# SiLU table load behind the last fp8 rounding, two gating products on VectorE, matmuls ahead of two transposes

## The chip, the cores and the metric

The kernel runs on all eight cores of one Trainium2 chip, each core working on its own 64 positions of four samples. The time is the device time of one execution in microseconds, that of the slowest core. The median before is 99.3 us (three runs, 98.8 to 100.03).

## The reference, cut to what matters

```python
# part 1: x + fp8(layernorm(x)) @ fp8(ctx) + mask          (ctx is 512x512 for each of 4 samples)
x_dq, w_dq = quant_dequant_e4m3(layernorm(x)), quant_dequant_e4m3(ctx)   # one amax over the whole tensor each
x = x + einsum('bmk,bkn->bmn', x_dq, w_dq) + mask
# part 2: a gated linear attention layer, which runs over the four samples as its sequence
h = silu(h_prev * conv_w[:, 0] + h * conv_w[:, 1])       # h = layernorm(x)
q, k, v, g = silu(h @ Wq), h @ Wk, h @ Wv, h @ Wg        # 16 heads
# rotary q, k; routing to one of 2 slots by the sign of a per-head logit; causal weights over earlier samples
o = (weights * dot(q, k)) @ v
o = (o - mean(o)) / sqrt(var(o) + 1e-5)                  # per head
x = x + (silu(g) * o) @ Wout
```

## The kernel before

Each core reads all of x (for the tensor-wide maximum) and the whole context, rounds its own rows and the context to fp8 parts, and multiplies. Its own rows are two tiles of 128 rows: tile t holds samples 2t and 2t+1, 64 positions each. The second part works by sample, l = 0 to 3, with q, k, v and g for sample l held as 128 partitions (the two halves of the heads) by 256 columns.

Every engine has its program written out by hand, in the order in which the calls stand at the end of its block, and the engines wait for each other by counting semaphores. Nothing reorders it. Five engines matter here:

- **ScalarE (ACT).** `ctx_z_round(l)` (L278) rounds one sample's context to fp8. `conv(t)` (L314) copies a transposed tile out of PSUM with a scale, `conv_silu(t)` (L321) makes `y` from it. `take_gate(l)` (L346) makes `sg = silu(g)`, `square_o(l)` (L350) squares `o`, `take_z(l)` (L354) copies transposed `z` out of PSUM. SiLU is in another function table than the identity with saturation that rounds to fp8, so the compiler puts a table load ahead of the first use after a change. At the start a throwaway SiLU (L224) and a throwaway identity (L225) load both tables once.
- **VectorE (DVE).** `conv(t)` (L526) adds the earlier sample's tap; for tile 0 it is four instructions, and the first half is posted after two. Behind `conv(0)` stand two `ctx_c_round` (L489). In the tail, `weigh(l)` (L593, 599, 601, 602) makes `o`, `variance(l)` (L608) sums its squares by head, `gate(l)` (L615) multiplies the gated output `og` by the head's root into `z`, `finish(t)` (L624) adds the residual.
- **GpSimd (POOL).** `gated(l)` (L733) makes `og = o * sg`, and `head_roots(l)` (L727, L728) makes one over the standard deviation by a power. Their order at the end is gated(2), head_roots(2), gated(3), head_roots(3).
- **TensorE (PE).** `attend(t, part)` (L809) multiplies the fp8 parts, `project` (L827) makes q and k (`Wqk`), v and g from `y`, `turn_z(l)` (L858) transposes z with two matmuls, `project_out(t)` (L871) multiplies by `Wo`: 16 matmuls for tile 0, 32 of half the width for tile 1. `keep_warm(n)` (L762) issues n matmuls of 128x512 bf16 on an identity; their result is read by nobody. `project_qk(0)` stands ahead of `attend(1, "c")`, which needs both last `ctx_c_round`; behind it stand project_qk(1), project_v(0) and the transposes of tile 1.
- **SyncE (SP)** issues the loads, and one store for each call of `finish`.

Of the kernel before, what the change touches and what calls it, by code (L numbers as in the profile page):

```python
# [11 lines left out]
def xattn_ffn_kernel(nc: bass.Bass, x, ctx, mask, w_qk, w_v, w_v_turned, w_g, w_o, c_consts, out):  # L12
# [7 lines left out]
    ACT = mybir.ActivationFunctionType  # L20
# [22 lines left out]
    with ExitStack() as es:  # L43
# [19 lines left out]
        half, mhalf = sb("half", [P, 1]), sb("mhalf", [P, HALF_H])  # L63
        silu_warm, table_warm = sb("silu_warm", [P, 1]), sb("table_warm", [P, 4], fp8)
# [145 lines left out]
        def _(act):  # L210
# [10 lines left out]

            act.wait_ge(s_const, 1)

            nc.scalar.activation(silu_warm[:, :], mhalf[:, 0:1], ACT.Silu)  # L224
            nc.scalar.activation(table_warm[:, 0:1], mhalf[:, 0:1], ACT.Identity, scale=mhalf[:, 0:1], saturate=True)  # L225


# [48 lines left out]
            def ctx_z_round(l):  # L276

                nc.scalar.activation(ctx_z[:, l, :], craw[:, l, :], ACT.Identity, scale=sc[:, 0:1],  # L278
                                     saturate=True).then_inc(s_ctx_z, 1)
# [26 lines left out]
            act.wait_ge(s_xqs, 1)  # L306
            scale_late()
            ctx_z_round(3)

            def conv(t):  # L310

# [72 lines left out]
        def _(dve):  # L384
# [203 lines left out]
            def weigh(l):  # L588

                n = l + 1  # L590
                room = weighed[:, (0, 0, 0, L - 1)[l]:, :]
                out = o[:, 0:1, :] if l == 0 else room[:, 0:n, :]
                ins = nc.vector.tensor_tensor(out.rearrange("p m (h d) -> p m h d", d=HDV),  # L593
                                              v[:, 0:n, 0:HALF_V].rearrange("p m (h d) -> p m h d", d=HDV),
                                              coef[:, pairs(l), :].unsqueeze(3).broadcast_to([P, n, HALF_H, HDV]), ALU.mult)
                if l:
                    link(ins)
                    if l == 2:
                        link(nc.vector.tensor_tensor(room[:, 0, :], room[:, 0, :], room[:, 2, :], ALU.add))
                    elif l == 3:  # L600
                        link(nc.vector.tensor_tensor(room[:, 0:2, :], room[:, 0:2, :], room[:, 2:4, :], ALU.add))
                    ins = nc.vector.tensor_tensor(o[:, l, :], room[:, 0, :], room[:, 1, :], ALU.add)
                ins.then_inc(s_o, 1)

            def variance(l):

                dve.wait_ge(s_osq, l + 1)
                nc.vector.tensor_reduce(hvar[:, l, :], osq[:, l, :].rearrange("p (h d) -> p h d", d=HDV), AX,  # L608
                                        ALU.add).then_inc(s_hvar, 1)

            def gate(l):

                dve.wait_ge(s_og, l + 1)
                dve.wait_ge(s_hroot, l + 1)
                nc.vector.tensor_tensor(z[:, l, :].rearrange("p (h d) -> p h d", d=HDV),  # L615
                                        og[:, l, :].rearrange("p (h d) -> p h d", d=HDV),
                                        hroot[:, l, :].unsqueeze(2).broadcast_to([P, HALF_H, HDV]), ALU.mult).then_inc(s_z, 1)
# [39 lines left out]
            gate(0)  # L657
            gate(1)
            variance(2)
            weigh(3)  # L660
            variance(3)
            gate(2)
            gate(3)
            finish(0)
            finish(1)
# [2 lines left out]
        def _(pool):  # L668
# [61 lines left out]
            def gated(l):  # L730
                pool.wait_ge(s_ge, l + 1)
                pool.wait_ge(s_o, l + 1)
                nc.gpsimd.tensor_tensor(og[:, l, :], o[:, l, :], sg[:, l, :], ALU.mult).then_inc(s_og, 1)  # L733
# [6 lines left out]
            gated(0)  # L740
            head_roots(1)
            gated(1)
            gated(2)
            head_roots(2)
            gated(3)
            head_roots(3)

        @block.tensor
        def _(pe):
# [102 lines left out]
            def turn_z(l):  # L852

                pe.wait_ge(s_z, l + 1)
                pe.wait_ge(*((s_qe, 4), (s_cv, 4), (s_ve, 3), (s_ve, 4))[l])
                dst = ps_z[l]
                for j in range(2):
                    ins = nc.tensor.transpose(dst[:, j * P:(j + 1) * P], z[:, l, j * P:(j + 1) * P], ident)  # L858
                ins.then_inc(s_Z, 1)

            def project_out(t):

                pe.wait_ge(s_wo, 16)
                pe.wait_ge(s_ze, 2 * t + 2)
                width = D // (t + 1)
                for part in range(t + 1):
                    if t == 1:
                        pe.wait_ge(s_ge, part + 2)
                    for b in range(K):
                        for l in range(2 * t, 2 * t + 2):  # L870
                            ins = nc.tensor.matmul(ps_out[t][part][side(l), 0:width],  # L871
                                                   zT[:, l, b % 2, b // 2 * TOK:(b // 2 + 1) * TOK],
                                                   Wo[:, b, part * width:(part + 1) * width], start=b == 0, stop=b == K - 1)
                    ins.then_inc(s_E, 1)
# [34 lines left out]
            turn_z(0)  # L909
            turn_z(1)  # L910
            project_out(0)
            turn_z(2)
            turn_z(3)
            project_out(1)

# [55 lines left out]
```

## Time and profile before

| | |
|---|---|
| median of the runs | 99.3 us |
| profiled execution, device time | 100.3 us |
| its span, slowest core (core 0) | 98.5 us |
| spans of the other seven cores | 94.8 to 96.1 us |
| mean granted TensorE clock, core 0 | 0.948 |
| mean granted TensorE clock, the others | 0.981 to 0.982 |
| busy on core 0: PE, DVE, ACT, POOL | 70%, 71%, 49%, 30% |

The span is counted from the first to the last instruction of a core; the device time of the same execution is 1.8 us more. Busy shares are averages over a load stage, in which the DMA engines set the time, and a compute stage from about 47 us on, in which dependences between engines set it. The rows further down come from that second stage.

### The profile page before, as it was taken

The numbers are of one execution on the slowest core, as the hardware profiler recorded it, in microseconds if no ns is written. First come the engines' busy times: TensorE is split into PE (matmuls) and PEld (weight loads), VectorE is DVE, ScalarE is ACT, GpSimd is POOL, SyncE is SP. The second block draws the span as 40 slices with busy tenths as digits, with TensorE's granted clock in tenths as the row PEclk, the third lists the DMA queues.
The fourth block names the chain that finished last, engine by engine and source line by source line (L and its number), as shares of the span: only waits on it lengthen the run. The fifth ranks groups of instructions, "written<-read, shape, count | busy, mean of one in ns | idle before, by whom it ended". The sixth has DMA issues, their size and how long they took to land.

```text
span 98.5 us, 1258 instructions; the slowest of 8 cores (94.8 to 98.5 us)
## 1 busy us (share of the span) xinstructions
PE 68.5 (70%) x425; PEld 38.7 (39%) x425; DVE 70.2 (71%) x143; ACT 48.0 (49%) x109; POOL 29.4 (30%) x42
## 2 busy tenths in 40 slices
PE   0077000497449979998838399996999797964990
PEld 0020000132123637933314166764877584312650
DVE  0008999999759778999987933659999999734021
ACT  2968697798900089891764801156534116111000
POOL 0040008700180330058193000200062675991000
PEclk9999999999995899999999958999999999999589
DMA  2999999999999999995000000000000000000211
GB/s 47 294 264 296 270 309 314 331 341 339 356 257 392 303 343 296 299 343 200 13 0 0 0 0 7 0 0 0 0 0 0 7 0 0 0 0 14 92 53 53
DMA packets 3751, 14.36 MB, mean 146 GB/s; under 512 B 417, under 2 KB 801, under 8 KB 3105
## 3 DMA queue, kind: packets, MB, share of 16 engines
q1 hardware_dynamic: 3600, 14.16, 45.2%
q10 hardware_dynamic: 146, 0.14, 0.7%
q8 instruction: 3, 0.05, 0.3%
q14 instruction: 2, 0.02, 0.1%
HBM read 13.77 MB, written 0.52 MB: 145 GB/s over the span
## 4 chain that ended last, share of the span: by engine, by line
DVE 28%; PE 23%; DMA 20%; ACT 8%; SPq 7%; issue 6%; POOL 4%; POOLq 2%; DVEq 0%
DMA craw<-in_ctx 20%; PE bank L827 7%; PE bank L871 5%; PE bank L762 5%; SPq L180 4%; SPq L186 3%; DVE ctx_a L483 2%; DVE cmax L410 2%; ACT cv L314 2%; PE bank L809 2%; DVE xq L469 2%; DVE val L465 2%; ACT ctx_z L278 2%; POOLq L43 2%; DVE dot L563 2%
## 5 line engine op out<-in xcount | busy, mean ns | idle before, releaser
L762 PE MATMUL bank<-ident 128*128 128x512 bf16 x69 | 20.1, 441 | 12.4 <-DMA craw<-in_ctx 12.4
L762 PEld LDWEIGHTS bank<-ident 128*128 128x128 bf16 x69 | 7.1, 111 | 24.1 <-issue 15.7
L410 DVE TENSOR_REDUCE cmax<-craw 128x1 f32<-128x1024 f32 (+1 forms) x9 | 9.5, 1089 | 1.9 <-DMA craw<-in_ctx 1.9
L827 PE MATMUL bank<-Wqk,y 128*64 128x256 f32 x64 | 8.9, 429 | 2.3 <-ACT y L321 2.3
L871 PE MATMUL bank<-Wo,squares 128*64 128x256 f32 (+1 forms) x48 | 9.0, 538 | 1.1 <-ACT squares L354 0.6
L246 ACT ACTIVATE squares<-X,nmean 128x512 f32<-128x512 f32 x12 | 8.3, 711 | 1.0 <-DVE nmean L424 0.9
L418 DVE BATCH_NORM_STATS2 bst<-X 128x6 f32<-128x512 f32 x6 | 3.9, 685 | 6.6 <-DMA X<-in_x 6.6
L278 ACT ACTIVATE ctx_z<-craw,sc 128x2048 fp8e4<-128x2048 f32 x4 | 8.0, 2000 | 0.0
L719 POOL TENSOR_TENSOR Wvc<-Wv,wv_head 128x512 f32<-128x512 f32 x4 | 5.7, 1448 | 7.5 <-ACT Wvc L296 7.5
L827 PEld LDWEIGHTS bank<-Wqk,y 128*64 128x64 f32 x64 | 5.9, 151 | 4.8 <-issue 3.2
L827 PE MATMUL bank<-Wvc,y 128*64 128x264 f32 x64 | 7.7, 388 | 0.0
L827 PE MATMUL bank<-Wg,y 128*64 128x256 f32 x64 | 7.3, 380 | 0.5 <-issue 0.5
L754 PE MATMUL bank<-mask_row,ones 1*64 1x512 f32 x8 | 3.7, 1066 | 5.6 <-DMA mask_row<-in_mask 5.6
L728 POOL TENSOR_TENSOR hroot<-hvar,mhalf 128x8 f32<-128x8 f32 x4 | 7.1, 1765 | 0.3
L401 DVE TENSOR_REDUCE xmax<-squares 128x2 f32<-128x1024 f32 x6 | 7.1, 1208 | 0.0
L871 PEld LDWEIGHTS bank<-Wo,squares 128*64 128x64 f32 x48 | 4.9, 168 | 4.4 <-issue 3.1
L827 PEld LDWEIGHTS bank<-Wg,y 128*64 128x64 f32 x64 | 5.4, 137 | 2.2 <-issue 0.9
L232 ACT ACTIVATE val<-X 128x512 f32<-128x512 f32 x8 | 5.0, 619 | 2.0 <-DMA X<-in_x 2.0
L827 PEld LDWEIGHTS bank<-Wvc,y 128*64 128x64 f32 x64 | 5.2, 137 | 1.8 <-issue 0.2
L679 POOL TENSOR_TENSOR ln<-ln,mhalf 128x1 f32<-128x1 f32 x2 | 2.1, 1044 | 12.6 <-DVE ln L512 12.6
L483 DVE TENSOR_SCALAR ctx_a<-craw,sc 128x2048 fp8e4<-128x2048 f32 x4 | 5.8, 1474 | 0.0
L270 ACT ACTIVATE val<-X,nb,rs 128x512 f32<-128x512 f32 x2 | 1.6, 806 | 7.9 <-POOL nb L709 7.9
(116 smaller groups left out, 118.0 us busy)
## 6 DMA issues: line engine op xcount, KB each, us to landing
X<-in_x SPq DMA_DIRECT2D x8, 512.0 KB, 10.1
craw<-in_ctx SPq DMA_DIRECT2D x7, 512.0 KB, 17.5
X<-in_w_v_turned SPq DMA_DIRECT2D x1, 1024.0 KB, 9.4
Wv<-in_w_v SPq DMA_DIRECT2D x1, 1024.0 KB, 12.2
Wqk<-in_w_qk SPq DMA_DIRECT2D x1, 1024.0 KB, 14.9
Wg<-in_w_g SPq DMA_DIRECT2D x1, 1024.0 KB, 17.5
Wo<-in_w_o SPq DMA_DIRECT2D x1, 1024.0 KB, 19.8
craw<-in_ctx SPq DMA_DIRECT2D x2, 256.0 KB, 19.7
```

Of the source, the lines that this page charges most:

```text
L180: sp.dma_start(X[:, at, :], x[c]).then_inc(s_x[c], 16)
L232: ins = nc.scalar.activation(val[:, i, :], X[:, c * PARTS + i, :], ACT.Identity, accum_out=rsum[:, c * PARTS + i:c * PARTS + i + 1])
L246: ins = nc.scalar.activation(square_bufs[c % 3][:, i, :], X[:, c * PARTS + i, :], ACT.Square, bias=nmean[:, at], accum_out=None if c in VE ...
L278: nc.scalar.activation(ctx_z[:, l, :], craw[:, l, :], ACT.Identity, scale=sc[:, 0:1], saturate=True).then_inc(s_ctx_z, 1)
L401: nc.vector.tensor_reduce(xmax[:, c * PARTS:(c + 1) * PARTS], square_bufs[c % 3], AX, ALU.max).then_inc(s_xmax, 1)
L410: return nc.vector.tensor_reduce(cmax[:, h:h + 1], craw[:, min(h // 2, L - 1), at], AX, ALU.max, apply_absolute_value=True)
L483: nc.vector.tensor_scalar(ctx_a[:, l, at], craw[:, l, at], sc[:, 0:1], 0.5, ALU.mult, ALU.mult, saturate=False).then_inc(s_ctx_a, len(parts))
L719: nc.gpsimd.tensor_tensor(Wvc[:, k, :, 0:HALF_V].rearrange("p s (h d) -> p s h d", d=HDV), Wv[:, k, :].rearrange("p (s h d) -> p s h d", s ...
L728: nc.gpsimd.tensor_tensor(hroot[:, l, :], hvar[:, l, :], mhalf[:, :], ALU.pow).then_inc(s_hroot, 1)
L762: nc.tensor.matmul(bank_[:, :].rearrange("p (k n) -> p k n", k=K), ident16[:, :], ident16[:, :].unsqueeze(1).broadcast_to([P, K, P]), star ...
L827: ins = nc.tensor.matmul(ps[half * TOK:(half + 1) * TOK, :], y[:, l // 2, k, side(l)], w(k, half), start=k == 0, stop=k == K - 1)
L871: ins = nc.tensor.matmul(ps_out[t][part][side(l), 0:width], zT[:, l, b % 2, b // 2 * TOK:(b // 2 + 1) * TOK], Wo[:, b, part * width:(part ...
```

## The change

Three things are edited.

1. The throwaway SiLU at the start is taken out, and one is issued on ScalarE behind `ctx_z_round(3)`, ahead of `conv(0)`.
2. The products `og` of samples 2 and 3 are made on VectorE by a new function `gated_late`, ahead of `weigh(3)` and behind `gate(2)`; each waits for ScalarE's gate of that sample and is followed by a wait for its own end. GpSimd's `gated(2)` and `gated(3)` go.
3. Four `keep_warm` matmuls into `ps_z[1]` (bank 3) are issued ahead of `turn_z(2)` and four more ahead of `turn_z(3)`.

```diff
--- before.py
+++ after.py
@@ -221,7 +221,6 @@
 
             act.wait_ge(s_const, 1)
 
-            nc.scalar.activation(silu_warm[:, :], mhalf[:, 0:1], ACT.Silu)
             nc.scalar.activation(table_warm[:, 0:1], mhalf[:, 0:1], ACT.Identity, scale=mhalf[:, 0:1], saturate=True)
 
 
@@ -306,6 +305,7 @@
             act.wait_ge(s_xqs, 1)
             scale_late()
             ctx_z_round(3)
+            nc.scalar.activation(silu_warm[:, :], mhalf[:, 0:1], ACT.Silu)
 
             def conv(t):
 
@@ -608,9 +608,14 @@
                 nc.vector.tensor_reduce(hvar[:, l, :], osq[:, l, :].rearrange("p (h d) -> p h d", d=HDV), AX,
                                         ALU.add).then_inc(s_hvar, 1)
 
+            def gated_late(l):
+
+                dve.wait_ge(s_ge, l + 1)
+                link(nc.vector.tensor_tensor(og[:, l, :], o[:, l, :], sg[:, l, :], ALU.mult))
+
             def gate(l):
 
-                dve.wait_ge(s_og, l + 1)
+                dve.wait_ge(s_og, min(l, 1) + 1)
                 dve.wait_ge(s_hroot, l + 1)
                 nc.vector.tensor_tensor(z[:, l, :].rearrange("p (h d) -> p h d", d=HDV),
                                         og[:, l, :].rearrange("p (h d) -> p h d", d=HDV),
@@ -657,9 +662,11 @@
             gate(0)
             gate(1)
             variance(2)
+            gated_late(2)
             weigh(3)
             variance(3)
             gate(2)
+            gated_late(3)
             gate(3)
             finish(0)
             finish(1)
@@ -740,9 +747,7 @@
             gated(0)
             head_roots(1)
             gated(1)
-            gated(2)
             head_roots(2)
-            gated(3)
             head_roots(3)
 
         @block.tensor
@@ -909,7 +914,9 @@
             turn_z(0)
             turn_z(1)
             project_out(0)
+            keep_warm(4, ps_z[1])
             turn_z(2)
+            keep_warm(4, ps_z[1])
             turn_z(3)
             project_out(1)
```

The orders below print the lines of each file, so a call that didn't move has another line number after the change. On ScalarE, around the last rounding of the context, before:

```order
L278 ACTIVATE ctx_z<-craw,sc 128x2048
L314 ACTIVATE cv<-bank,consts 128x128 x4
L321 ACT_TABLE_LOAD
L321 ACTIVATE y<-cv 128x256 x2
L328 ACTIVATE craw<-bank 128x128
```

and with the change (`silu_warm` is the throwaway SiLU, `craw` here holds the rotated q and k):

```order
L277 ACTIVATE ctx_z<-craw,sc 128x2048
L308 ACT_TABLE_LOAD
L308 ACTIVATE silu_warm<-mhalf 128x1
L314 ACTIVATE cv<-bank,consts 128x128 x4
L321 ACTIVATE y<-cv 128x256 x2
```

The load that stood between the copies and the SiLU of tile 0 stands ahead of the copies; no second load follows. The two loads at the start have become one.

On VectorE, the tail, as a difference (L620 is `gate`, L614 `gated_late`, L608 `variance`, L593 to 602 `weigh(3)`):

```order
-L615 TENSOR_TENSOR craw<-craw,hroot 128x256 x2
+L620 TENSOR_TENSOR craw<-craw,hroot 128x256 x2
 L608 TENSOR_REDUCE hvar<-craw 128x8
+L614 TENSOR_TENSOR craw<-craw 128x256
 L593 TENSOR_TENSOR X<-craw,coef 128x1024
 L601 TENSOR_TENSOR X<-X 128x512
 L602 TENSOR_TENSOR craw<-X 128x256
 L608 TENSOR_REDUCE hvar<-craw 128x8
-L615 TENSOR_TENSOR craw<-craw,hroot 128x256 x2
+L620 TENSOR_TENSOR craw<-craw,hroot 128x256
+L614 TENSOR_TENSOR craw<-craw 128x256
+L620 TENSOR_TENSOR craw<-craw,hroot 128x256
```

One product stands between the variance of sample 2 and `weigh(3)`, and one between the last two calls of `gate`.

On TensorE, the end of the program (L863 is `turn_z`, two matmuls a sample; L876 `project_out`; L767 `keep_warm`):

```order
L863 MATMUL bank<-consts,craw 128x128 x4
L876 MATMUL bank<-Wo,squares 64x512 x8
L767 MATMUL bank<-ident 128x512 x4
L863 MATMUL bank<-consts,craw 128x128 x2
L767 MATMUL bank<-ident 128x512 x4
L863 MATMUL bank<-consts,craw 128x128 x2
L876 MATMUL bank<-Wo,squares 64x256 x16
```

The two groups of L767 are new; the order lists matmuls of half the partitions in pairs, so that its x8 and x16 are 16 and 32 matmuls in the trace.

## Rows read from the trace of the kernel before

**Rows 1.** The page of the slowest core: its head, and the granted TensorE clock in 40 slices.

```profile
span 98.5 us, 1258 instructions; the slowest of 8 cores (94.8 to 98.5 us)
...
PEclk9999999999995899999999958999999999999589
```

**Rows 2.** ACT in order of time, core 0 (start us, us, engine, line, operation, idle before and its releaser).

```profile
5.75 0.63 ACT L232 ACTIVATE val<-X 128x512 f32<-128x512 f32 x1 [0.92 <-DMA X<-in_x]
...
48.83 2.01 ACT L278 ACTIVATE ctx_z<-craw,sc 128x2048 fp8e4<-128x2048 f32 x1
53.18 1.14 ACT L314 ACTIVATE cv<-bank,consts 128x128 f32<-128x128 f32 x4 [2.33 <-PE bank L819]
54.34 1.28 ACT L321 ACT_TABLE_LOAD   x1
55.64 0.72 ACT L321 ACTIVATE y<-cv 128x256 f32<-128x256 f32 x2
```

**Rows 3.** DVE in order of time, core 0, the same columns.

```profile
54.36 0.86 DVE L526 SCALAR_TENSOR_TENSOR cv<-bank,consts,cv 128x64 f32<-128x64 f32 x4 [0.78 <-ACT cv L314]
55.13 2.35 DVE L489 TENSOR_SCALAR ctx_c<-ctx_a 128x2048 fp8e4<-128x2048 fp8e4 x2
```

**Rows 4.** PE in order of time, core 0, middle of the program.

```profile
47.19 1.89 PE L762 MATMUL bank<-ident 128*128 128x512 bf16 x8
...
53.63 1.05 PE L809 MATMUL bank<-ctx_a,xqT 128*64 128x512 fp8e4 x8 [0.49 <-DVE ctx_a L483]
56.20 3.26 PE L827 MATMUL bank<-Wqk,y 128*64 128x256 f32 x16 [1.51 <-ACT y L321]
59.18 1.51 PE L809 MATMUL bank<-ctx_c,xqT 128*64 128x512 fp8e4 x8
```

**Rows 5.** PE in order of time, core 1, at the same place.

```profile
55.29 1.95 PE L827 MATMUL bank<-Wqk,y 128*64 128x256 f32 x16 [1.51 <-ACT y L321]
```

**Rows 6.** Busy us by stretch, core 0: PE, PEld, DVE, ACT, POOL, clock, DMA share, GB/s.

```profile
53.00:56.50 3.50, 1.50 (x14) 0.66 (x14) 2.72 (x7) 3.15 (x7) 0.00 (x0) 1.00 0.00 0
87.30:90.50 3.20, 0.87 (x4) 0.40 (x4) 1.02 (x2) 0.77 (x2) 1.64 (x1) 1.00 0.00 0
```

**Rows 7.** POOL in order of time, core 0, the last head roots and gating products.

```profile
82.24 0.73 POOL L733 TENSOR_TENSOR craw<-craw 128x256 f32<-128x256 f32 x1 [1.54 <-ACT craw L346]
83.05 1.05 POOL L727 TENSOR_SCALAR hvar<-hvar 128x8 f32<-128x8 f32 x1
84.19 2.08 POOL L728 TENSOR_TENSOR hroot<-hvar,mhalf 128x8 f32<-128x8 f32 x1
...
87.04 0.25 POOL L727 TENSOR_SCALAR hvar<-hvar 128x8 f32<-128x8 f32 x1
87.38 1.64 POOL L728 TENSOR_TENSOR hroot<-hvar,mhalf 128x8 f32<-128x8 f32 x1
```

**Rows 8.** Line 593 of core 0: ns shortest/median/longest, first and last start, shapes.

```profile
L593 DVE TENSOR_TENSOR X<-craw,coef x3: 685/957/1689, 70.7 to 82.4; 128x512 f32<-128x512 f32 x1, 128x768 f32<-128x768 f32 x1, 128x1024 f32<-128x1024 f32 x1
```

**Rows 9.** DVE in order of time, core 0, tail.

```profile
82.36 1.69 DVE L593 TENSOR_TENSOR X<-craw,coef 128x1024 f32<-128x1024 f32 x1
...
85.72 0.42 DVE L608 TENSOR_REDUCE hvar<-craw 128x8 f32<-128x256 f32 x1 [0.48 <-ACT craw L350]
...
89.12 0.43 DVE L615 TENSOR_TENSOR craw<-craw,hroot 128x256 f32<-128x256 f32 x1 [1.88 <-POOL hroot L728]
```

**Rows 10.** ACT in order of time, core 0: the gate of sample 2.

```profile
81.80 0.37 ACT L346 ACTIVATE craw<-bank 128x256 f32<-128x256 f32 x1
```

**Rows 11.** PE in order of time, core 0, projections and tail.

```profile
67.52 3.67 PE L827 MATMUL bank<-Wqk,y 128*64 128x256 f32 x32 [0.80 <-ACT y L321]
...
87.30 0.44 PE L858 MATMUL bank<-consts,craw 128*128 128x128 f32 x2
89.60 0.44 PE L858 MATMUL bank<-consts,craw 128*128 128x128 f32 x2 [1.87 <-DVE craw L615]
90.56 5.36 PE L871 MATMUL bank<-Wo,squares 128*64 128x256 f32 x32 [0.52 <-issue]
```

## The prediction

> **What bounds the kernel now.** I read the page's head first: core 0 is the slowest with a span of 98.5 us, the other seven lie between 94.8 and 96.1, and the row of the granted clock has two notches in the second half of the program, one a little past the middle and one near the end [rows 1]. In both notches TensorE stands at the lower of its two levels, 1.2 instead of 2.4 GHz. Next I followed the chain of waits backwards through the timelines. From the end: `project_out(1)` runs from 90.56 to 95.92 [rows 11], released by sample 3's z, which waits for the POOL root (L728, 87.38 to 89.02) and one gate on DVE at 89.12 [rows 7, 9]. From the middle: `conv_silu(0)` starts at 55.64 behind a table load of 1.28 us, and PE had idled 1.51 us for it when `project_qk(0)` began at 56.20 [rows 2, 4]. Between the two the chain is work of DVE and PE that moves as one block when the middle moves.
>
> **Edit 1, the table load.** What goes at the start was covered: ScalarE idled 0.92 us before its first tile at 5.75, waiting for a DMA [rows 2], so removing a load ahead of that is worth nothing. In the middle, `ctx_z_round(3)` ends at 48.83 + 2.01 = 50.84 and `conv(0)` starts at 53.18, released by PE: a gap of 2.33 us [rows 2]. Into it go a load of 1.28 and a throwaway SiLU (some 0.2), ending at 52.3, so it is covered with 0.8 us to spare; without that cover it would delay `conv(0)` one for one. In exchange `y` no longer waits for the load. It becomes bound by DVE: the taps start at 54.36, the first half is posted after two of four instructions that took 0.86 together, near 54.83 [rows 3], and ScalarE starts at about 54.87 instead of 55.64. That is 0.77 earlier, so `project_qk(0)` starts at 55.43.
>
> What is late next is `attend(1, "c")`, behind `project_qk(0)` on PE. It also needs both `ctx_c_round`, which end at 55.13 + 2.35 = 57.48 [rows 3] and do not move. On core 1, at full clock, the sixteen matmuls of `project_qk(0)` took 1.95 us with their overlap into the next group, 1.75 to its start [rows 5]: from 55.43 that is 57.18, so `attend` now waits for DVE and starts at 57.5. Undisturbed it would have started at 56.20 + 1.75 = 57.95. **A core whose clock stayed up gains 0.45 us.** Core 0's fell: the same sixteen matmuls took 3.26, and `attend` began at 59.18 and took 1.51 instead of about 1.05 [rows 4]. If the clock holds there, core 0 gains 59.18 - 57.5 = 1.68, and 0.45 on `attend` itself, **2.1 us**. Does it hold? Over the 3.5 us before the fall PE was busy 1.50 us [rows 6]. The change halves the one idle stretch of 1.51 us, adding 0.77 us of matmuls to that stretch (about 2.3 of 3.5). The load moved cannot hurt PE. I take that it holds.
>
> Here a rule of the Trainium skill speaks against the edit. The trace has the next instruction of ScalarE starting 0.02 us after the load's end (54.34 + 1.28 = 55.62, then 55.64) [rows 2]. The page "ScalarE: Activation LUTs", section "What ACT_TABLE_LOAD costs", adds a drain and puts a switch of tables at about 2.66 us. By that figure, as an estimate, the switch would end at 53.7, `conv(0)` would start 0.5 late, and the sum would be 0.2 higher.
>
> **Edit 2, the gating products.** Removed from POOL: gated(2) (0.73 us at 82.24) and gated(3) (about 0.7, between L728 and the L727 at 87.04) [rows 7]. Added to DVE: two products of 256 columns; the nearest rows are other 256-column DVE instructions at 0.42 [rows 9], plus 0.03 for the linked wait. The first one's added wait, for ScalarE's gate of sample 2, is met at 81.80 + 0.37 = 82.17 [rows 10], before DVE comes to it at 82.37; were it late, `weigh(3)` and all behind it would queue. Its 0.45 us push `weigh(3)` back. Against that: line 593 took 685 ns at 512 columns and 957 at 768, so 1024 should take 1.23, but took 1.69 [rows 8], exactly while gated(2) was on POOL. POOL shows the other side: L727 took 1.05 under that instruction and 0.25 at 87.04 with DVE idle [rows 7]. The two engines hold each other up. So 0.46 of stall is removed, 0.45 of product added, and L727, now under the new product, may stall `weigh(3)` by its 0.2. hvar(3), at 85.72 + 0.42 = 86.14 before [rows 9], comes between 86.15 and 86.35.
>
> gate(2) then follows at once, as its root, no longer behind gated(2), is ready by about 85.9 (`weigh(3)` to 84.25, then 1.64). The head roots of sample 3 start at 86.44 if free: 0.25 + 0.07 + 1.64 gives 88.40, gate(3) from 88.5 to 88.93. Bound from above: L727 first waits for gate(2), then L728 for the late product, which puts L728 at 87.42, and z(3) at 89.6. Before, z(3) came at 89.12 + 0.43 = 89.55. So z(3) gains between 0 and 0.6 us.
>
> **Edit 3, the matmuls.** `project_out(0)` ends where `turn_z(2)` begins, 87.30, and z(2) is already there, so the first four are pure delay for `turn_z(2)`, which no one waits for but the rest of PE's queue. Eight such matmuls took 1.89 with 0.17 of tail, so 0.86 for four [rows 4]. PE: matmuls to 88.16, `turn_z(2)` 0.3 more, matmuls to 89.32, `turn_z(3)` then, against 89.60 before [rows 11]. With z(3) ready earlier, PE's own queue is the bound and **0.28 us is won**; with z(3) at its upper bound, nothing. I take 0.28, since both orders of arrival lie near it.
>
> The larger item is the clock. From 87.30 to 90.50 PE was busy 0.87 us of 3.2 at a granted clock of 1.00 [rows 6]; then the level fell, as `project_out(1)` began, and its 32 matmuls took 5.36 [rows 11]. Thirty-two matmuls of the same width at full clock took 3.67 [rows 11]. With 1.72 us of added matmuls PE is busy about 2.6 of 3.2. That is far above both stretches that preceded a fall, so I take the clock to stay at 2.4 GHz: **1.69 us**. `finish(1)`, the store and what follows are unchanged.
>
> **Sum.** On core 0: 2.13 + 0.28 + 1.69 = 4.1, from the profiled execution's 100.3 to 96.2. The other cores gain 0.45 + 0.28 + 1.69 = 2.4, and 96.1 - 2.4 = 93.7 stays under core 0's 94.4. The median of 99.3 is 1.0 below the profiled execution: the runs (98.8 to 100.0) spread by about what the notch in the middle costs, 1.7, so they are probably executions with and without it on the slowest core. Without it the kernel before is at 98.6, and 98.6 - 2.4 is 96.2 too. I say **96.3 us**, 3.0% below the median.
>
> **Rivals.**
> - *The end's clock falls all the same*, a little later, inside `project_out(1)`. For: the transposes and the 0.52 us before `project_out(1)` remain; against: PE's busy share there nearly triples. It gives back up to 1.69: 98.0 us. Chance 0.13.
> - *The notch in the middle stays* on the slowest core. For: before it PE was busy 1.50 of 3.5 us on core 0, so the margin was thin, and other idle stretches of the middle are untouched. Against: 0.77 us of idle goes. It leaves about 1.5: 97.8 us. Chance 0.13.
> - *Slower*: the clock falls before the added matmuls, while the outputs of tile 0 are made. Then the eight of them, which are on PE's queue ahead of z(3), cost 3.4 instead of 1.7, and `project_out(0)` some 1.6 more, while `project_out(1)` stays slow: 98.6 - 0.45 + 1.7 + 1.6 = 101.5 us. It decides if the level is already low at 87.3. Against it: PE is busy nearly without a break from 67.5 to there. Chance 0.04.
> - *The table switch costs what the page says, or the gate comes no earlier*: 96.5 us, each inside the forecast's own spread; 0.06 for the first.
> - *VectorE and POOL collide more than bounded*, z(3) at 90: 96.9 us. Chance 0.04.
>
> **How the numbers follow.** The forecast has 0.60, and with the last two 0.70 lies at or under 97.3, the point 2% below the median (about what a measurement of this kernel tells from no change). The two clock rivals share 0.26 with the span from 97.3 to 98.6, a small part of it a partial fall that still counts as faster. Faster 0.70, same 0.25, slower 0.05. The range runs from 95.6 (both engines free of each other, core 0's late start absent) to 98.0, where the first two rivals begin to end.
>
> **What would show it.** Edit 1: one table load on ScalarE directly behind the last `ctx_z`, none before `y`, PE's idle time before `project_qk(0)` near 0.75, `attend(1, "c")` released by DVE, and no notch on any core in the middle. Edit 2: line 593 at 1024 columns in 1.2 to 1.45, the last L728 starting before 87.1 minus the shift of the middle. Edit 3: granted clock 1.00 through the last 32 matmuls, and those in about 3.7 us. A notch at either place, or `turn_z(3)` starting later behind `project_out(0)` than the 2.3 us of before, would make the prediction wrong.

## The result, and the profile after

The changed kernel takes **95.66 us** in the median of four runs (94.85 to 97.23) against 99.66 us for the kernel before (four runs, 98.8 to 100.25). The ratio is 0.958, with a 95% interval from 0.944 to 0.971: faster, by 4.2%, where 3.0% was forecast. Sixteen executions of the changed kernel, over three occasions, have a median of 95.1 us; 51 of the kernel before, in the experiments below, one of 99.0. A ratio and its interval leave out executions more than 1.5% above the fastest of the same kernel; in the experiments that keeps 5 of 29, 6 of 11 and 10 of 11 executions of the kernel before (medians 97.8, 98.7 and 99.05), while the medians of all of them are 99.0, 99.06 and 99.0, so there the medians of all executions are compared, which carry no interval.

The slowest core of the profiled execution is core 6, at 93.0 us, with the clock at its higher level all through the second half. Head of the page, and the row of the clock:

```profile
span 93.0 us, 1271 instructions; the slowest of 8 cores (91.8 to 93.0 us)
...
PEclk9999999999999999999999999999999999999999
```

Both notches that [rows 1] has in the second half are gone. The eight cores lie between 91.8 and 93.0 us. ScalarE of core 6 in order of time (start us, us, engine, line, operation, idle before and its releaser), to be held against [rows 2]:

```profile
47.66 2.01 ACT L277 ACTIVATE ctx_z<-craw,sc 128x2048 fp8e4<-128x2048 f32 x1
49.69 1.28 ACT L308 ACT_TABLE_LOAD   x1
50.98 0.20 ACT L308 ACTIVATE silu_warm<-mhalf 128x1 f32<-128x1 f32 x1
52.01 1.14 ACT L314 ACTIVATE cv<-bank,consts 128x128 f32<-128x128 f32 x4 [0.82 <-PE bank L824]
53.69 0.80 ACT L321 ACTIVATE y<-cv 128x256 f32<-128x256 f32 x2 [0.54 <-DVE cv L526]
```

The table load lies in ScalarE's wait for the transposes, with 0.82 us left over, and `y` starts 1.68 us after `conv(0)` does, instead of 2.46. VectorE and TensorE of the same core, for [rows 3] and [rows 4, 5]:

```profile
53.18 0.86 DVE L526 SCALAR_TENSOR_TENSOR cv<-bank,consts,cv 128x64 f32<-128x64 f32 x4 [0.77 <-ACT cv L314]
53.96 2.35 DVE L489 TENSOR_SCALAR ctx_c<-ctx_a 128x2048 fp8e4<-128x2048 fp8e4 x2
```

```profile
52.47 1.05 PE L814 MATMUL bank<-ctx_a,xqT 128*64 128x512 fp8e4 x8 [0.50 <-DVE ctx_a L483]
54.25 1.95 PE L832 MATMUL bank<-Wqk,y 128*64 128x256 f32 x16 [0.73 <-ACT y L321]
56.36 1.05 PE L814 MATMUL bank<-ctx_c,xqT 128*64 128x512 fp8e4 x8 [0.16 <-DVE ctx_c L489]
```

PE idles 0.73 us for `y` instead of 1.51, the sixteen matmuls of `project_qk(0)` take 1.95, and `attend(1, "c")` is now released by VectorE's `ctx_c_round`, after 0.16 us of waiting. The tail, for [rows 7], [rows 9] and [rows 11], first POOL, then DVE, then PE, all of core 6:

```profile
79.63 2.62 POOL L735 TENSOR_TENSOR hroot<-hvar,mhalf 128x8 f32<-128x8 f32 x1
82.93 0.30 POOL L734 TENSOR_SCALAR hvar<-hvar 128x8 f32<-128x8 f32 x1 [0.68 <-DVE hvar L608]
83.31 1.69 POOL L735 TENSOR_TENSOR hroot<-hvar,mhalf 128x8 f32<-128x8 f32 x1
```

```profile
79.53 1.23 DVE L593 TENSOR_TENSOR X<-craw,coef 128x1024 f32<-128x1024 f32 x1
...
82.42 0.42 DVE L608 TENSOR_REDUCE hvar<-craw 128x8 f32<-128x256 f32 x1 [0.48 <-ACT craw L350]
...
85.13 0.42 DVE L620 TENSOR_TENSOR craw<-craw,hroot 128x256 f32<-128x256 f32 x1 [1.63 <-POOL hroot L735]
```

```profile
80.34 3.65 PE L876 MATMUL bank<-Wo,squares 128*64 128x512 f32 x16 [0.62 <-ACT squares L354]
83.92 1.04 PE L767 MATMUL bank<-ident 128*128 128x512 bf16 x4
84.80 0.38 PE L863 MATMUL bank<-consts,craw 128*128 128x128 f32 x2
85.01 1.03 PE L767 MATMUL bank<-ident 128*128 128x512 bf16 x4
85.88 0.38 PE L863 MATMUL bank<-consts,craw 128*128 128x128 f32 x2
86.78 3.67 PE L876 MATMUL bank<-Wo,squares 128*64 128x256 f32 x32 [0.52 <-issue]
```

`weigh(3)` at 1024 columns took 1.23 us and not 1.69; the last head root starts at 83.31, the gate of sample 3 ends at 85.55. PE comes to `turn_z(3)` only at 85.88: the gate had been ready for 0.33 us. The last 32 matmuls took 3.67 instead of 5.36 us.

Times counted from `attend(1, "a")` and from `project_out(0)` don't depend on how late a core's context arrived. By them the eight cores of one kernel agree within 0.03 us wherever the clock does. Worked out from each core's timeline in the profiled executions (two figures in one field are the range over the cores):

| us | before | after | moved |
|---|---|---|---|
| attend(1, a) to project_qk(0) | 2.56 | 1.79 | -0.77 |
| attend(1, a) to attend(1, c), clock up | 4.30 | 3.90 | -0.40 |
| attend(1, a) to project_out(0), clock up | 28.29 | 27.87 | -0.42 |
| the same with a fall in the middle (core 0) | 29.99 | none | |
| project_out(0) to end of gate(3) | 5.93 | 5.22 | -0.71 |
| project_out(0) to turn_z(3) | 5.99 | 5.54 | -0.45 |
| project_out(0) to project_out(1) | 6.95 | 6.44 | -0.51 |
| project_out(1), 32 matmuls | 5.23 to 5.36 | 3.67 | -1.6 to -1.7 |
| project_out(0) to the last addition | 12.63 to 12.77 | 10.57 | -2.1 to -2.2 |

An undisturbed core, one without a fall in the middle, thus gained 0.42 + 2.15 = 2.6 us. The time gained 4.0. The experiments ask which edit gave what, and where the other 1.4 us came from.

### The profile page after: what moved, and what is told of

Same layout as the page of the kernel before. It is cut to its first block, busy times and chain, and to the rows that moved or that the text cites. A ratio compares the mean times of both kernels' runs of the same rounds, so it can differ in the third digit from the quotient of the medians.

```text
span 93.0 us, 1271 instructions; the slowest of 8 cores (91.8 to 93.0 us)
## 1 busy us (share of the span) xinstructions
PE 65.9 (71%) x433; PEld 36.2 (39%) x433; DVE 69.7 (75%) x145; ACT 46.7 (50%) x108; POOL 27.9 (30%) x40
## 4 chain that ended last, share of the span: by engine, by line
PE 35%; DVE 22%; ACT 14%; DMA 13%; issue 5%; POOL 4%; SPq 3%; DVEq 0%; ACTq 0%
PE bank L832 19%; DMA X<-in_x 13%; PE bank L876 8%; DVE cmax L410 5%; DVE ctx_c L489 4%; SPq L180 3%; ACT squares L245 3%; POOL tree L705 3%; PE bank L767 3%; DVE ctx_a L483 3%; ACT cv L314 2%; DVE xq L469 2%; PE bank L814 2%; DVE val L465 2%; ACT ctx_z L277 2%
## 5 line engine op out<-in xcount | busy, mean ns | idle before, releaser
L767 PE MATMUL bank<-ident 128*128 128x512 bf16 x77 | 21.2, 416 | 9.3 <-DMA craw<-in_ctx 9.2
L767 PEld LDWEIGHTS bank<-ident 128*128 128x128 bf16 x77 | 7.3, 106 | 22.1 <-issue 15.2
L832 PE MATMUL bank<-Wqk,y 128*64 128x256 f32 x64 | 7.5, 381 | 1.5 <-ACT y L321 1.5
L876 PE MATMUL bank<-Wo,squares 128*64 128x256 f32 (+1 forms) x48 | 7.3, 453 | 1.1 <-ACT squares L354 0.6
L735 POOL TENSOR_TENSOR hroot<-hvar,mhalf 128x8 f32<-128x8 f32 x4 | 7.6, 1911 | 0.3
L832 PEld LDWEIGHTS bank<-Wqk,y 128*64 128x64 f32 x64 | 5.0, 137 | 3.9 <-issue 2.4
L876 PEld LDWEIGHTS bank<-Wo,squares 128*64 128x64 f32 x48 | 3.9, 137 | 3.7 <-issue 3.1
L734 POOL TENSOR_SCALAR hvar<-hvar 128x8 f32<-128x8 f32 x4 | 1.4, 342 | 11.6 <-DVE hvar L608 11.5
```

The costliest lines, as they stand in the source:

```text
L735: nc.gpsimd.tensor_tensor(hroot[:, l, :], hvar[:, l, :], mhalf[:, :], ALU.pow).then_inc(s_hroot, 1)
L767: nc.tensor.matmul(bank_[:, :].rearrange("p (k n) -> p k n", k=K), ident16[:, :], ident16[:, :].unsqueeze(1).broadcast_to([P, K, P]), star ...
L832: ins = nc.tensor.matmul(ps[half * TOK:(half + 1) * TOK, :], y[:, l // 2, k, side(l)], w(k, half), start=k == 0, stop=k == K - 1)
L876: ins = nc.tensor.matmul(ps_out[t][part][side(l), 0:width], zT[:, l, b % 2, b // 2 * TOK:(b // 2 + 1) * TOK], Wo[:, b, part * width:(part ...
```

## The experiments

Two theories went in. **A**: the time is that of the slowest of eight cores, and the clock's fall in the middle, which not every core has, picks that core; so the change gains the chain's 2.6 us and more. **B**: the chain of an undisturbed core is all there is, and the rest is the luck of the few executions drawn.

A fall of the clock to 1.2 GHz (a notch, in the expectations) shows in the mean granted clock of a core: every execution lists it, and a core with one fall reads about 0.982, with two 0.965, with none 1.00. That gives the number of falls for every core of every execution, beside the profiled ones, though not where they came: some come in the load stage, as on core 0 in [rows 1] at the thirteenth slice, and with the whole change 5 cores of 128 still have one. In what follows a share of cores is such a count over all executions of that kernel.

The kernels ran on three occasions, each on another chip and each beside the kernel before: the first four of the table after it, then the next four, then the last four. The changed kernel itself did not run on the second.

| kernel | executions | median us | mean span of a core | cores with 0, 1, 2 or more falls | ratio, interval |
|---|---|---|---|---|---|
| before, three occasions | 51 | 99.0 | 95.2 | 14%, 61%, 25% | |
| load only | 12 | 97.34 | 94.2 | 29%, 66%, 5% | 0.998 (0.992 to 1.004) |
| gating only | 12 | 98.30 | 94.1 | 35%, 47%, 18% | 0.994 (0.983 to 1.006) |
| matmuls only | 12 | 97.65 | 94.2 | 71%, 21%, 8% | 0.993 (0.984 to 1.003) |
| all three | 6 | 95.33 | 92.5 | 94%, 6%, 0 | 0.977 (0.966 to 0.988) |
| without the load's move | 6 | 96.79 | 93.6 | 79%, 21%, 0 | 0.976 (0.966 to 0.986) |
| without the gating's | 6 | 96.49 | 93.3 | 96%, 4%, 0 | 0.977 (0.968 to 0.987) |
| without the matmuls | 6 | 96.61 | 93.2 | 56%, 42%, 2% | 0.982 (0.975 to 0.989) |
| load put back, four matmuls in the middle | 6 | 96.73 | 93.2 | 98%, 2%, 0 | 0.979 (0.971 to 0.986) |
| matmuls 0 and 4 | 4 | 95.21 | 92.4 | 100%, 0, 0 | 0.961 (0.956 to 0.967) |
| matmuls 2 and 4 | 6 | 95.39 | 92.5 | 98%, 2%, 0 | 0.963 (0.958 to 0.968) |
| 2 and 4, product earlier | 6 | 95.35 | 92.4 | 94%, 6%, 0 | 0.961 (0.956 to 0.966) |
| all three again | 6 | 94.98 | 92.5 | 98%, 2%, 0 | 0.963 (0.958 to 0.969) |

In each of these, as before, the time is the slowest core's span plus 1.8 us. By the ratios only the last four kernels are faster than the one before by 2% and more; the verdict on the other eight is unclear. What the experiments show best are the intervals within a core and the counts of falls; the differences of the medians are named with that in mind.

### The SiLU table load alone

```diff
-            nc.scalar.activation(silu_warm[:, :], mhalf[:, 0:1], ACT.Silu)
             nc.scalar.activation(table_warm[:, 0:1], mhalf[:, 0:1], ACT.Identity, ...)
...
             ctx_z_round(3)
+            nc.scalar.activation(silu_warm[:, :], mhalf[:, 0:1], ACT.Silu)
```

> Only the SiLU table load is moved. Theory A (the middle notch is part of the time of the kernel before, because on most executions at least one of eight cores has it and the slowest core is then that one): 0.45 us of the chain of waits and the notch go together, 97.2 us or a ratio near 0.98, no notch in the middle on any core, the notch at the end still there on all eight. Rival B (only the chain counts, the notch of the middle was one core's accident in one execution): 0.45 us, a ratio of 0.995.

Measured 97.34 us, 1.7 under the median before, about what A said (97.2); B's 98.5 lies above every one of the twelve (96.9 to 97.96), though the ratio, 0.998 (0.992 to 1.004), would fit B's 0.995 and not A's 0.98. No core of the profiled execution has a fall in the middle; all eight have the interval of 27.87 from `attend(1, "a")` to `project_out(0)`. One part of A's text is wrong: the fall at the end was not on all eight cores. It came on three, as the mean clock of the cores shows (core 7 has two falls, both near the end):

```profile
core 2: 93.6 us, clock 0.982
core 3: 94.5 us, clock 0.982
...
core 5: 93.9 us, clock 1.000
core 6: 93.3 us, clock 1.000
core 7: 95.2 us, clock 0.964
```

On five cores the last 32 matmuls took 3.67 us though the tail's instructions and PE's wait for the gate (5.93 us from `project_out(0)`, as before) were unchanged. Why the fall there became rarer than before, where the profiled execution had it on all eight, isn't settled; nothing in the tail differs but when it comes.

### The gating products alone

```diff
             variance(2)
+            gated_late(2)
             weigh(3)
             variance(3)
             gate(2)
+            gated_late(3)
             gate(3)
```

with `gated(2)` and `gated(3)` gone from POOL.

> Only the two gating products move to VectorE. Theory A: sample 3's gate ends 0.7 us earlier against the start of project_out(0), turn_z(3) follows at once, and PE's idle time ahead of it shrinks from 1.87 to about 1.2 us; the clock still falls at the end, so 0.7 us are won, ratio 0.993. Rival B: the shorter gap is enough to hold the clock on most cores, and the last 32 matmuls take 3.7 us: 2.4 us won, ratio 0.976.

Measured 98.30 us, 0.7 under the median before (the ratio is unclear): A in the time, and half of B in the trace. The gate of sample 3 ends 5.23 us after `project_out(0)`, on all cores, as in the full change. The clock then held on four cores and fell on four, at the same 1.26 us of idle time. PE of core 3, then of core 5:

```profile
85.37 0.44 PE L863 MATMUL bank<-consts,craw 128*128 128x128 f32 x2
87.07 0.44 PE L863 MATMUL bank<-consts,craw 128*128 128x128 f32 x2 [1.26 <-DVE craw L620]
88.03 5.36 PE L876 MATMUL bank<-Wo,squares 128*64 128x256 f32 x32 [0.52 <-issue]
```

```profile
84.18 0.44 PE L863 MATMUL bank<-consts,craw 128*128 128x128 f32 x2
85.88 0.44 PE L863 MATMUL bank<-consts,craw 128*128 128x128 f32 x2 [1.26 <-DVE craw L620]
86.84 3.67 PE L876 MATMUL bank<-Wo,squares 128*64 128x256 f32 x32 [0.52 <-issue]
```

The same instructions, the same waits, and 5.36 against 3.67 us. An idle stretch of this size is not one that either keeps or loses the clock; it loses it sometimes. The slowest of eight cores is then nearly always one that lost it: in 12 executions it had at least one fall every time.

### The eight matmuls alone

```diff
             project_out(0)
+            keep_warm(4, ps_z[1])
             turn_z(2)
+            keep_warm(4, ps_z[1])
             turn_z(3)
```

> Only the two groups of four matmuls are added. Theory A: they lie inside PE's wait for sample 3's gate, so turn_z(3) starts where it did, the granted clock is 1.00 at the end on all cores, and the last 32 matmuls take 3.67 us instead of 5.36: 1.7 us won, ratio 0.983; notches in the middle still turn up. Rival B (the clock level is not set by PE's own work there): no gain, ratio 1.00.

Measured 97.65 us, 1.35 under the median before (A 1.7, B none; the ratio is unclear). One of the twelve took 102.89 us, with a mean clock of 0.877 to 0.928 on cores 0 to 3; no trace shows where the clock fell there. In the profiled execution the last 32 matmuls took 3.67 on all eight cores, `turn_z(3)` starts 5.99 us after `project_out(0)` as before, and the whole tail took 11.08 instead of 12.7. So A's mechanism holds. Core 7 still has a fall in the middle, with the interval to `project_out(0)` at 29.98, and is the slowest, at 95.6 us; the next is at 94.0. The three single edits sum to 1.66 + 0.70 + 1.35 = 3.7 us, and all three together gave:

### All three

> All three edits, for more executions of the slowest core's time beside the kernel before. Theory A: every core 2.6 us shorter than an undisturbed core before, and the time lower by 4 us, since the notch in the middle goes as well: ratio 0.958 to 0.965. Rival B (the 4 us came from the few executions drawn): ratio near 0.973, as forecast from the chain on an undisturbed core alone.

The median is 95.33 us, 3.7 under the median before, and later 94.98, 4.0 under it (all_again, below). The interval of the ratio, 0.977 (0.966 to 0.988), holds B's 0.973 and lies just above A's range; that of the other occasion, 0.963 (0.958 to 0.969), holds A's range and not B's 0.973. By the medians of all executions, A.

### All but the table load

> The change with the SiLU table load put back. Theory A (the time is that of the slowest of eight cores, and a core with the clock's notch in the middle, about one in five here, is nearly always that one): mean span of a core some 0.8 us over the full change (0.45 of the chain, the rest notches), the device time 1.9 us over it, near 97.2 us. Rival B (notches in the middle cost the device time no more than they cost a mean core): 0.8 us over the full change, 96.2 us.

Measured 96.79 us, 1.7 above the 95.1 of the full change; a mean core 1.05 above (93.56 to 92.51). A said 1.9 and 0.8, B 0.8 for both. That is nearer A, but it does not decide: six executions (95.58 to 98.48) are few, the 95.1 comes from other chips, and with four matmuls in the middle (below) the time was the same without the falls. In four of the six the slowest core had a fall. The profiled execution shows the middle at its worst. PE of core 7, the slowest, where the releaser and the 1.50 us of idle time are those of [rows 4]:

```profile
54.01 1.05 PE L814 MATMUL bank<-ctx_a,xqT 128*64 128x512 fp8e4 x8 [0.49 <-DVE ctx_a L483]
56.57 3.46 PE L832 MATMUL bank<-Wqk,y 128*64 128x256 f32 x16 [1.50 <-ACT y L321]
59.76 1.31 PE L814 MATMUL bank<-ctx_c,xqT 128*64 128x512 fp8e4 x8
```

It has 3.46 us for the sixteen matmuls, 29.98 to `project_out(0)` instead of 28.29, and a span of 96.7 us; cores without a fall lie from 92.5 to 93.9. Two more cores fell at this place (29.91 and 29.97 to `project_out(0)`) and have spans of 94.7 and 93.9 us, as they had begun earlier. Both ingredients are there: this core also began `attend(1, "a")` 1.1 us later than any other (54.01 against 51.2 to 52.9).

### All but the gating products

> The change with both gating products back on POOL. Theory A: sample 3's gate ends 0.7 us later, of which PE's own queue had covered 0.3, so the last 32 matmuls start 0.44 us later at full clock: 95.9 us. Rival B: with the longer idle stretch the clock falls at the end on part of the cores, 97 us.

Measured 96.49 us, 1.4 above the change; a mean core 0.8 above. In the profiled execution the step is as A had it: `turn_z(3)` at 5.99 instead of 5.54, the tail 11.08 instead of 10.57 on all cores, no fall at the end. B is out for the profiled execution, and 2 of 48 cores have a fall in all. That the time rose by more than the trace's 0.5 us isn't due to the clock alone: a slowest core at 95.7 us in one execution has a clock of 1.00. It probably lies in when the cores began, which this experiment doesn't control. All four kernels of this occasion have a mean core 0.15 to 0.35 us longer than the change's 92.5 with the intervals and the falls added up.

### All but the eight matmuls

> The change without the eight added matmuls. Theory A: the clock falls at the end on about two cores in three, as with each of the other two edits alone, and one such core sets the time: turn_z(3) 0.3 us earlier, the last 32 matmuls 1.7 us longer there, 96.8 us. Rival B: the table load and the gating products together leave PE's idle time so short that the clock holds on most cores and on the slowest: 95.3 us or less.

Measured 96.61 us (A 96.8, B 95.3 or less). In the profiled execution five of eight cores have the fall at the end (32 matmuls in 5.33 to 5.36 us), three don't (3.67); over all executions 44% of cores have a fall, and the slowest core had one in all six. Where the clock held, the tail was 10.37 us, 0.2 shorter than in the change. So the eight matmuls cost each core 0.2 us and give up to 1.7 back on one that would have fallen.

### Matmuls in the middle, in place of the table load

```diff
             attend(1, "a")
+            keep_warm(4)
             project_qk(0)
```

with the load put back where it was.

> The change with the SiLU table load put back, and four matmuls on the identity ahead of project_qk(0), inside PE's wait for y. Theory A (the notch in the middle comes from PE's idle stretch before project_qk(0)): no core has it any more, while y and attend(1, c) come where they came before: 0.45 us over the full change, 95.9 us. Rival B (only the shorter chain helps, the notch comes from elsewhere): notches on about one core in five stay, 97.2 us.

The mechanism is A's: 1 of 48 cores shows a fall, where 10 of 48 did without the four matmuls, and the intervals are otherwise those of before (2.56 and 28.29). PE of core 2, the slowest:

```profile
53.07 1.05 PE L814 MATMUL bank<-ctx_a,xqT 128*64 128x512 fp8e4 x8 [0.49 <-DVE ctx_a L483]
54.05 1.04 PE L767 MATMUL bank<-ident 128*128 128x512 bf16 x4
55.62 1.95 PE L832 MATMUL bank<-Wqk,y 128*64 128x256 f32 x16 [0.53 <-ACT y L321]
57.37 1.06 PE L814 MATMUL bank<-ctx_c,xqT 128*64 128x512 fp8e4 x8
```

`project_qk(0)` still waits for `y`, 0.53 us now with the matmuls in between, and takes 1.95. So without PE's idle stretch of 1.5 us the fall in the middle is nearly gone, the chain of waits being the same. But the time is 96.73 us, not 95.9: no better than the 96.79 with the falls. A mean core is 0.35 shorter than there, as A wants it, yet the slowest of eight was as late. In five of the six the slowest core had no fall; one of them took 95.6 us with a clock of 1.00. What a fall in the middle is worth in the median of the slowest core, apart from how late that core began, can't be told from six executions.

### Fewer matmuls at the end

```diff
             project_out(0)
-            keep_warm(4, ps_z[1])
             turn_z(2)
             keep_warm(4, ps_z[1])
```

> The change without the four matmuls ahead of turn_z(2); four stay ahead of turn_z(3). Theory A (the eight are more than PE's wait holds, and half of them keep the clock): PE is free 0.4 us before sample 3's gate ends, turn_z(3) starts with the gate, 0.3 us earlier than in the change, and the clock stays up: a mean core 0.3 us shorter, 92.2 us. Rival B: the idle stretch that opens lets the clock fall at the end on part of the cores, and the time is 1 us over the change.

And two in place of the first four:

> The change with two matmuls instead of four ahead of turn_z(2). Theory A: PE's queue was the last to be ready for turn_z(3), by 0.3 us; it is now ready just before the gate, turn_z(3) starts 0.3 us earlier against project_out(0), no notch at the end. Rival B (the gate was the last): turn_z(3) starts where it did.

Both moved `turn_z(3)` to 5.28 us after `project_out(0)`, 0.26 earlier, and the tail to 10.37, on all cores, with the last 32 matmuls at 3.67 and no fall at the end in either profiled execution (core 3 of the second had one in the load stage). PE of core 5 with two and four:

```profile
82.99 0.60 PE L767 MATMUL bank<-ident 128*128 128x512 bf16 x2
83.43 0.38 PE L863 MATMUL bank<-consts,craw 128*128 128x128 f32 x2
83.65 1.03 PE L767 MATMUL bank<-ident 128*128 128x512 bf16 x4
84.69 0.44 PE L863 MATMUL bank<-consts,craw 128*128 128x128 f32 x2
85.64 3.67 PE L876 MATMUL bank<-Wo,squares 128*64 128x256 f32 x32 [0.52 <-issue]
```

A in both: PE's own queue was last in the change, by 0.33 us less the gate's way to PE. The times, 95.21 and 95.39, against 94.98 for the change beside them, don't show the 0.2 us; a mean core (92.4, 92.5, 92.5) does no more, where A of the first had 92.2. B of the first (a clock that falls) is out for the 32 cores of four executions.

### The product of sample 3 in VectorE's wait

```diff
             def gated_late(l):
                 dve.wait_ge(s_ge, l + 1)
+                dve.wait_ge(s_o, l + 1)
                 link(...)
...
             weigh(3)
+            gated_late(3)
             variance(3)
             gate(2)
-            gated_late(3)
             gate(3)
```

> As with two matmuls ahead of turn_z(2), and the gating product of sample 3 moved ahead of variance(3), into VectorE's wait of 0.48 us for ScalarE's squares. Theory A: POOL's head root of sample 3 no longer meets that product, its two instructions take 0.25 and 1.64 as on an idle VectorE instead of 0.30 and 1.69, the gate ends 0.1 us earlier, and turn_z(3) is 0.35 to 0.4 us earlier than in the change. Rival B: nothing beyond the 0.3 of the matmuls.

POOL of core 5:

```profile
83.25 0.30 POOL L735 TENSOR_SCALAR hvar<-hvar 128x8 f32<-128x8 f32 x1 [0.77 <-DVE hvar L608]
83.64 1.64 POOL L736 TENSOR_TENSOR hroot<-hvar,mhalf 128x8 f32<-128x8 f32 x1
```

The power of the head root did shorten, from 1.69 to 1.64 us (the instruction ahead of it stayed at 0.30), but the product made `variance(3)` end 2.60 us after `project_out(0)` instead of 2.50: the gate ends at 5.22 us, as before, and `turn_z(3)` at 5.28 is that of two matmuls alone. B. The time is 95.35 us.

### The change again

> The change once more, on the chip of the three others, as what they are held against: mean span of a core 92.5 us, 95.3 to 95.7 us in all, no notch in more than one core of ten.

A mean core at 92.50 and one core of 48 with a fall, as expected. The time, 94.98 us, is below the 95.3 to 95.7 expected.

## Why the prediction was wrong, point by point

The direction and the state of the clock after the change came as written, and the gain of an undisturbed core within 0.2 us. The time did not: the measured ratio of 0.958 on the 99.3 that the prediction started from is 95.1 us, under the 95.6 where its range begins. In the order of the prediction:

- **Table load.** Covered, with 0.82 us to spare (0.8 forecast); `project_qk(0)` 0.77 earlier; `attend(1, "c")` released by VectorE; 0.42 us on the chain (0.45). Removing the load at the start cost nothing seen. A page's figure spoke against it: the Trainium skill, "ScalarE: Activation LUTs", section "What ACT_TABLE_LOAD costs", has a drain in each switch and some 2.66 us; here the load at 49.69 took 1.28 and the next instruction started 0.01 us after its end. The measurement decides. By that page's figure, as an estimate, `conv(0)` would have started some 0.5 us later than it did; in fact ScalarE still waited 0.82 us for PE ahead of it.
- **Gating products.** `weigh(3)` lost its stall of 0.46 (1.23 us). The variance of sample 3 came no later (2.50 us after `project_out(0)`, 2.52 before), where 0 to 0.2 was allowed. Hence z(3) gained 0.71, above the upper bound of 0.6: this bound was **mis-sized**. It let the head root begin at 86.44, just behind the late end of the range for the variance (86.35), where the early end came true. That was 0.2 too late; the root and the instruction ahead of it then took 2.07 us, 0.1 more than the 1.96 allowed. POOL's root for sample 2 did pay, 2.62 us under VectorE's instructions, where nobody waited.
- **Matmuls.** PE's queue was the last for `turn_z(3)`; 0.45 won where 0.28 stood. The term was mis-sized because the transposes of sample 2 were priced at 0.3 and the next matmuls began 0.21 after them (84.80 to 85.01), and because the first four matmuls began 3.58 us after `project_out(0)` did, where `turn_z(2)` had begun after 3.68.
- **The clock.** At 2.4 GHz through the last 32 matmuls, 3.67 us; the middle's fall gone. Both as forecast, and the experiments with either edit alone bear it out.
- **Sum per core.** 2.6 us for an undisturbed core (2.4 forecast), 0.17 of it the mis-sized term of the matmuls. For a core with a fall in the middle the interval to `project_out(0)` went from 29.99 to 27.87, the 2.1 us forecast for core 0.
- **From a core to the time: the step that failed.** The prediction took one profiled execution, kept core 0's late beginning (0.9 us behind core 1 at `attend(1, "a")`) as a constant of the kernel, so that core 0 stayed the slowest at a span of 94.4, and put the kernel without a fall in the middle at 98.6, 0.7 under its median. Runs showed another picture. The lateness belongs to the execution: in the change's profile core 0 began that step earlier than six of the other seven (51.36; the others 51.05 to 52.47), and in further executions a late beginning turned up on other cores (core 1 at 54.84 in the profile of two and four matmuls, with no fall anywhere before it). The slowest core of sixteen executions of the change has a span of 93.7 us on average, which is what the prediction had worked out for the latest of the other seven. And the profiled execution of before, at 100.3, was one of the longest; in 51 more of that kernel the median was 99.0.
- **The size of that step.** A quarter of the cores of the kernel before had two or more falls, with a mean span of 96.7, against 95.0 with one; the slowest core was one with two or more in 39 of the 51. The counts don't say where a second fall came; without the first edit (all but the load) 21% of cores have one, three of eight in the profiled execution in the middle. So most of the executions before already held a second fall in their time, and the change took it away: slowest core 97.2 to 93.7 us on average (3.5), mean core 95.2 to 92.5 (2.7); by the medians of the time, 99.0 to 95.1, the gain is 3.9. The forecast of 3.0 was 2.4 for a core and 0.6 for the fall in the middle. Some 0.2 of what is missing are terms of the chain; the rest, 0.3 us by the averages and 0.8 by the four runs' 4.0, is this step: the share of the fall, together with the late beginnings it combines with, in the time of the slowest of eight.
- **An estimate of it.** Take the spans of the change's sixteen executions, less 1.69 us for each fall, add the 0.93 us of chain and tail (0.42 and 11.08 - 10.57), and let falls strike each core by chance at the 14%, 61% and 25% of the kernel before. The slowest core then comes to 97.0 us on average and a mean core to 95.2, where 97.2 and 95.2 were measured. With one fall at most on a core the slowest comes to 95.9. Second falls, landing on cores whatever their beginning, are thus worth some 1.1 us of the average time, where the prediction had 0.7. The same reckoning gives 93.9 for the matmuls in the middle, where 95.0 was measured, so it is not the whole account.
- **Rivals.** The clock falling all the same at the end, and the fall staying in the middle, occurred in no profiled execution of the change; in all sixteen, 5 cores of 128 had a fall. The slower case left no sign in any of them. That the gate comes no earlier, and that VectorE and POOL collide more than bounded, fell with the 0.71.

What stays open is how this step divides between the fall and the late beginnings with which it combines; the two experiments that should have parted them (all but the load, and the matmuls in the middle) came out at the same time though one had the falls and the other had not. The two are not fully apart either: core 0's fall in the load stage of the kernel before came behind a wait of 2.29 us for its context (0.16 to 0.73 on the others), so there a late arrival stands ahead of both the fall and the late beginning. Open too is why moving the load alone made the fall at the end rarer.

## What to carry to other kernels

On eight cores the time is a maximum: an event that strikes about one core in five, like a fall of TensorE's clock behind a 1.5 us wait, is in most executions' time, while the profile of one execution shows it on one core and invites taking it for an accident. Count it over all cores and executions, from each core's mean clock, before it is priced, and measure the edits in intervals between two instructions of the same core, which here agreed to 0.04 us where the times scattered by 2. Matmuls on an identity in a wait of PE were a cheap insurance here (0.2 us, and none with the four ahead of `turn_z(3)` alone) against up to 1.7 us on the core that decides.

## What the runs showed of the hardware

- The same instructions with the same waits kept 2.4 GHz on four cores and fell to 1.2 GHz on four, in one execution of the gating products alone, with 1.26 us of idle time between two transposes. With 1.87 us there, in one execution of the load alone, five cores kept it and three fell.
- A fall costs about the same in the middle and at the end: 1.62 to 1.70 us from `attend(1, "a")` to `project_out(0)`, and 1.56 to 1.69 on the last 32 matmuls, where the profile has a single fall that begins with them.
- VectorE and POOL hold each other up when both work: 1024 columns took 1.69 us beside a POOL product of 256 columns and 1.23 beside POOL's power of 8 columns, while that power took 2.62 us beside VectorE's products and 1.64 alone.
